# Attention steps regrouped on TensorE, expert routing lists built on two engines, weight splits placed after the first gathers

## What was changed

In each body the transposes of the finished output move from slot 2 to slot 1, the projection of queries and keys from slot 3 to slot 2, and `turn` 1 from slot 4 to slot 3; slots 4 and 7 then have nothing beside. VectorE takes its copy of the output's transposes (psM1) ahead of that of the attention rows (psM0). In the starting steps the clearing of psO comes right behind the last addition to V, and ScalarE does one small Exp ahead of the bodies. In the routing ScalarE makes four of the eight `isrow` columns of a chunk, by a Square of the difference and a Relu of 1 minus that; the first weights' `low` and the first `low_x` come behind part of the gate factors' arithmetic (`kept`), the differences `dif` come ahead of them, and ScalarE does the exponential of `dif` and a small Silu ahead of the first `high_x`. Declarations of buffers and semaphores are left out below.

```diff
...
 TILES_B = BLOCKS * RC
 LIST = 8
 LISTS = 2 * NT // LIST
+ROWS_ACT = 4
 GC = 16
 GROUP = 2 * NT // GC
 ROUND = 1.5 * 2.0 ** 23
...
                                          scale=SCALE).then_inc(b_exp, 1)
             for w in STEPS_A:
                 start(w)
+            act.wait_ge(setup, 3)
+            nc.scalar.activation(warm[:], eps[:], ACT.Exp)
             for w in ALL:
                 body(w)
                 if w.b == BODIES - TPB:
...
                     if w.s == 0:
                         dve.wait_ge(s_w, 16 * 5)
                     add_v(w.proj)
+                if w.proj == TPB:
+                    dve.wait_ge(a_v, TPB + 1)
+                    for n in range(2):
+                        ins = nc.vector.memset(psO[n][:], 0.0)
+                    ins.then_inc(o_zero, 1)
                 if w.norm is not None:
                     low_qk(w.norm)
                 if w.proj is not None:
...
                 if 3 <= w.b < B + 3:
                     gates(w.b - 3, 1)
                 split_group(1)
-                if c is not None:
-                    dve.wait_ge(c_at_ps, c + 1)
-                    nc.vector.tensor_copy(aT[:].rearrange("p k t -> p (k t)"), psM[0][:, 0:D]).then_inc(c_at, 1)
                 if o is not None:
                     bat, quad, side = o // (2 * QUADS), o % QUADS, o // QUADS % 2
                     back = psM[1][:].rearrange("p (t h d) -> p t h d", t=QUAD, h=QUAD)
...
                             "p t (h d) -> p t h d", h=QUAD),
                         back[:, :, :, 0:HD], orec[:].rearrange("p t (h a) -> p t h a", a=1).to_broadcast([P, QUAD, QUAD, HD]),
                         ALU.mult).then_inc(o_at, 1)
+                if c is not None:
+                    dve.wait_ge(c_at_ps, c + 1)
+                    nc.vector.tensor_copy(aT[:].rearrange("p k t -> p (k t)"), psM[0][:, 0:D]).then_inc(c_at, 1)
                 split_group(2)
                 if w.rope is not None:
                     squares(w.rope)
...
                 if w.s == 2:
                     mod_rows()
                 start(w)
-            dve.wait_ge(a_v, TPB + 1)
-            for n in range(2):
-                ins = nc.vector.memset(psO[n][:], 0.0)
-            ins.then_inc(o_zero, 1)
             for w in ALL:
                 body(w)
             d = LAST - 1
...
                     turn(w.turn, 0)
                 if m == 1 and t is not None:
                     project_v(t)
+                if m == 1 and o is not None:
+                    out = bank(1, o_at, o + 1)
+                    pe.wait_ge(o_copy, o + 1)
+                    for n in range(QUAD):
+                        mm = nc.tensor.transpose(out[:, n * P:(n + 1) * P], OT[:, o % 2, n * P:(n + 1) * P], idn[:])
+                    mm.then_inc(o_ps, 1)
                 if m == 2 and c is not None:
                     out = bank(0, c_at, c + 1)
                     pe.wait_ge(o_at, 2 * QUADS * (c // TPB) + (c % TPB // QUAD + 1) * QUADS)
                     for k in range(KD):
                         mm = nc.tensor.transpose(out[:, k * P:(k + 1) * P], AT[:, c // TPB % 2, c % TPB, k * P:(k + 1) * P], idn[:])
                     mm.then_inc(c_at_ps, 1)
-                if m == 2 and o is not None:
-                    out = bank(1, o_at, o + 1)
-                    pe.wait_ge(o_copy, o + 1)
-                    for n in range(QUAD):
-                        mm = nc.tensor.transpose(out[:, n * P:(n + 1) * P], OT[:, o % 2, n * P:(n + 1) * P], idn[:])
-                    mm.then_inc(o_ps, 1)
-                if m == 3 and t is not None:
+                if m == 2 and t is not None:
                     project_qk(t)
                 if m == 3 and c is not None:
                     pe.wait_ge(c_at, c + 1)
...
                         mm = nc.tensor.matmul(out[:, 0:D], aT[:, k, :], wog[:, c // TPB, k, :],
                                               start=(k == 0), stop=(k == KD - 1))
                     mm.then_inc(c_proj, 1)
-                if m in (4, 5, 6) and w.turn is not None:
-                    turn(w.turn, m - 3)
+                if m in (3, 5, 6) and w.turn is not None:
+                    turn(w.turn, (3, 5, 6).index(m) + 1)
                 if m == 5 and d is not None:
                     pe.wait_ge(c_h2, 2 * d + 2)
                     out = bank(0, c_h2T, d + 1)
...
                     ins = nc.scalar.activation(yr[:, v, r, :], psY[v][:, r, :], ACT.Copy, scale=mrow[:, v, r:r + 1])
                 ins.then_inc(m_y, 1)
 
+
+            act.wait_ge(l_place, 1)
+            for c in range(LISTS):
+                if c >= 2:
+                    act.wait_ge(l_sum, c - 1)
+                for k in range(ROWS_ACT):
+                    n, t = (c * LIST + k) // NT, (c * LIST + k) % NT
+                    ins = nc.scalar.activation(away[:, c % 2, k, :], K.upto16[:], ACT.Square, bias=nplace[:, n, t:t + 1])
+                ins.then_inc(l_away, 1)
+                act.wait_ge(l_away, c + 1)
+                nc.scalar.activation(isrow[:, c % 2, 0:ROWS_ACT, :], away[:, c % 2, :, :], ACT.Relu, bias=cnt[:, 65:66], scale=-1.0).then_inc(l_row_act, 1)
+
             for n in range(W2):
                 high(0, 0, n)
-            high_x(0, 0)
             act.wait_ge(r_dif, 1)
             nc.scalar.activation(dif[:], dif[:], ACT.Exp).then_inc(r_exp, 1)
+            nc.scalar.activation(warm[:], cnt[:, 0:1], ACT.Silu)
+            high_x(0, 0)
 
             def body(u, i, more):
                 for p in range(STEPS_E):
...
             link(nc.vector.tensor_scalar(tileb[:], posf[:], 1.0 / P, -0.5 + 0.5 / P, ALU.mult, ALU.add))
             link(nc.vector.tensor_scalar(tileb[:], tileb[:], ROUND, None, ALU.add))
             link(nc.vector.tensor_scalar(tileb[:], tileb[:], -ROUND, None, ALU.add))
-            link(nc.vector.scalar_tensor_tensor(out=placeb[:], in0=tileb[:], scalar=-float(P), in1=posf[:], op0=ALU.mult, op1=ALU.add))
+            link(nc.vector.scalar_tensor_tensor(out=nplace[:], in0=tileb[:], scalar=float(P), in1=posf[:], op0=ALU.mult, op1=ALU.subtract))
+            nc.vector.scalar_tensor_tensor(out=placeb[:], in0=tileb[:], scalar=-float(P), in1=posf[:], op0=ALU.mult, op1=ALU.add).then_inc(l_place, 1)
+            dve.wait_ge(l_place, 1)
 
 
             for c in range(LISTS):
...
                     dve.wait_ge(l_sum, c - 1)
                 for k in range(LIST):
                     n, t = (c * LIST + k) // NT, (c * LIST + k) % NT
-                    nc.vector.tensor_scalar(isrow[:, c % 2, k, :], K.upto16[:], placeb[:, n, t:t + 1], None, ALU.is_equal)
+                    if k >= ROWS_ACT:
+                        nc.vector.tensor_scalar(isrow[:, c % 2, k, :], K.upto16[:], placeb[:, n, t:t + 1], None, ALU.is_equal)
                     g = (c * LIST + k) % GC
                     ins = nc.vector.tensor_scalar(token[:, c % 2, k, :], K.upto16[:, 0:TILES_B], tileb[:, n, t:t + 1],
                                                   K.token16[:, g:g + 1], ALU.is_equal, ALU.mult)
...
                 dve.wait_ge(m_xh, i + 1)
                 nc.vector.tensor_tensor(xl[:, u, :, :], psX[:], xh[:, u, :, :], ALU.subtract).then_inc(m_xT, 1)
 
-            for n in range(W2):
-                low(0, 0, n)
-            low_x(0, 0)
-            nc.vector.tensor_copy(come[:, 0, :], lists[:, 0, 2 * RC:3 * RC]).then_inc(l_come, 1)
-
             for n in range(2):
-                src = (LG, lg2)[n]
+                ins = nc.vector.tensor_tensor(dif[:, n, :, :], (LG, lg2)[n][:], over(val[:, n, :]), ALU.subtract)
+            ins.then_inc(r_dif, 1)
+
+            def kept(n):
                 link(nc.vector.scalar_tensor_tensor(out=tmp[:], in0=LG[:], scalar=-1.0, in1=LG[:], op0=ALU.mult, op1=ALU.max))
                 link(nc.vector.tensor_tensor(tmp[:], tmp[:], over(val[:, n, :]), ALU.max))
                 link(nc.vector.tensor_tensor(keep[:, n, :, :], over(val[:, n, :]), LG[:], ALU.subtract))
                 link(nc.vector.scalar_tensor_tensor(out=keep[:, n, :, :], in0=tmp[:], scalar=2.0 * JITTER, in1=keep[:, n, :, :],
                                                     op0=ALU.mult, op1=ALU.is_ge))
-                ins = nc.vector.tensor_tensor(dif[:, n, :, :], src[:], over(val[:, n, :]), ALU.subtract)
-            ins.then_inc(r_dif, 1)
-
+
+            kept(0)
 
             link(nc.vector.scalar_tensor_tensor(out=come_f, in0=no, scalar=float(B * S), in1=come_f, op0=ALU.mult, op1=ALU.add))
             link(nc.vector.tensor_copy(lists[:, 2, 0:TILES_B], come_f))
+            for n in range(W2):
+                low(0, 0, n)
+            low_x(0, 0)
+            nc.vector.tensor_copy(come[:, 0, :], lists[:, 0, 2 * RC:3 * RC]).then_inc(l_come, 1)
+            kept(1)
+
+
             link(nc.vector.tensor_scalar(fac, row, 1.0 / P, -0.5 + 0.5 / P, ALU.mult, ALU.add))
             link(nc.vector.tensor_scalar(fac, fac, ROUND, None, ALU.add))
             link(nc.vector.tensor_scalar(fac, fac, -ROUND, None, ALU.add))
...
```

(8 more changed lines are left out.)

## What the kernel has to compute

```python
def reference(x, qkv_w, qkv_b, out_w, out_b, gate_w, w1, w2, w3, c, wmod):
    mod = (silu(c) @ wmod).reshape(4, 6, 1, 256)
    sa, ca, ga, sb, cb, gb = (mod[:, i] for i in range(6))
    ga, gb = (sign(g) * max(abs(g), 0.25) for g in (ga, gb))
    h = layernorm(x) * (1 + ca) + sa
    q, k, v = split_heads(h @ qkv_w.T + qkv_b)
    q, k = unit(rotate(q)), unit(rotate(k))
    attn = softmax(q @ k.T * 16 ** -0.5) @ v
    x = x + ga * (attn @ out_w.T + out_b)
    h = layernorm(x) * (1 + cb) + sb
    logits = h @ gate_w                       # 4096 tokens x 8 experts
    mult, sel = sparse_mixer_top2(logits)     # two experts and factors per token
    y = sum over the two experts e of mult * ((silu(h @ w1[e]) * (h @ w3[e])) @ w2[e])
    return x + gb * y
```

## Baseline

| | us |
|---|---|
| median of the timed runs | 1475.59 |
| lowest to highest of them | 1474.73 to 1476.72 |
| the profiled execution | 1474.35 |
| its span in the trace | 1472.4 |
| TensorE busy | 1313.4 (89%) |
| VectorE busy | 979.1 (67%) |
| ScalarE busy | 981.4 (67%) |
| GpSimd busy | 816.9 (55%) |

### Profiler output for the unedited kernel

How to read it: one execution, slowest core, us unless ns; L and a number is a source line. 1 busy time by engine, 2 the same in 40 slices (tenths; PEclk the granted TensorE clock), 3 DMA queues, 4 the chain that set the end, 5 groups by cost and what they waited for, 6 DMA issues and landing times. The chain is left out here.

```text
span 1472.4 us, 32436 instructions
## 1 busy us (share of the span) xinstructions
PE 1313.4 (89%) x12357; PEld 879.0 (60%) x12357; DVE 979.1 (67%) x1861; ACT 981.4 (67%) x1150; POOL 816.9 (55%) x744
## 2 busy tenths in 40 slices
PE   6569999999999999999724899999999999999990
PEld 3333344444444443333413788888888888888880
DVE  5865676666666664222486787787778777777865
ACT  2568787777777777999312567666766767676650
POOL 4646667677676774111202566665666666566631
PEclk9979999999999999999856999999999999999995
DMA  3003100001000000000163566766776777677716
GB/s 120 19 15 105 66 23 30 23 27 30 27 30 23 26 23 20 25 23 26 58 236 137 195 207 225 247 213 207 243 239 209 222 238 228 202 239 243 214 32 228
DMA packets 118613, 181.98 MB, mean 124 GB/s; under 512 B 11812, under 2 KB 94628, under 8 KB 118520
## 3 DMA queue, kind: packets, MB, share of 16 engines
q1 hardware_dynamic: 101016, 161.99, 31.9%
q0 software_dynamic: 17504, 18.71, 6.3%
HBM read 155.44 MB, written 27.05 MB: 124 GB/s over the span
## 5 line engine op out<-in xcount | busy, mean ns | idle before, releaser
L455 ACT ACTIVATE EX<-psS 128x1024 f32<-128x1024 f32 x512 | 501.8, 1025 | 116.6 <-PE psS L921 113.1
L1610 PE MATMUL psG<-xh,wh 128*128 128x256 f16 x1248 | 342.4, 274 | 6.7 <-DVE wl L1463 5.3
L1610 PE MATMUL psG<-xh,wl 128*128 128x256 f16 x1248 | 342.4, 274 | 0.0
L1610 PE MATMUL psG<-xl,wh 128*128 128x256 f16 x1248 | 342.3, 274 | 0.0
L949 PE MATMUL psO<-EX,V 128*17 128x256 f32 x4096 | 272.1, 384 | 0.0
L1463 DVE SCALAR_TENSOR_TENSOR wl<-wf,wh 128x2048 f16<-128x2048 f32 x117 | 266.7, 2280 | 0.0
L1284 ACT ACTIVATE wh<-wf 128x2048 f16<-128x2048 f32 x117 | 224.1, 1915 | 33.8 <-DMA wf<-w 33.8
L921 PE MATMUL psS<-QT,KT 64*128 64x512 f16 x1024 | 194.8, 389 | 13.1 <-ACT EX L455 6.0
L1310 ACT ACTIVATE sg<-psG 128x512 f32<-128x512 f32 x156 | 93.1, 597 | 163.8 <-PE psG L1610 163.8
L1594 PE MATMUL psY<-wh,hh 128*128 128x256 f16 x624 | 170.9, 274 | 2.3 <-ACT yr L1297 2.3
L1594 PE MATMUL psY<-wl,hh 128*128 128x256 f16 x624 | 170.9, 274 | 0.0
(11 more groups left out here) (231 smaller groups left out, 1879.9 us busy)
## 6 DMA issues: line engine op xcount, KB each, us to landing
wf<-w SPq DMA_DIRECT2D x117, 1024.0 KB, 7.1
xA<-x SPq DMA_DIRECT2D x32, 128.0 KB, 2.0
sum_dram<-zero SPq DMA_DIRECT2D x4, 1024.0 KB, 4.8
X<-x_dram SPq DMA_DIRECT2D x1, 4096.0 KB, 15.5
wf<-sum_dram SPq DMA_DIRECT2D x8, 512.0 KB, 7.3
y<-X SPq DMA_DIRECT2D x8, 512.0 KB, 5.5
xC<-x SPq DMA_DIRECT2D x28, 128.0 KB, 2.2
x_dram<-x SPq DMA_DIRECT2D x28, 128.0 KB, 1.7
```

Of the source, the lines that this page charges most:

```text
L455: nc.scalar.activation(EX[:, n % EXN, :], psS[n % 2][:].rearrange("p h q -> p (h q)"), ACT.Exp, scale=SCALE).then_inc(b_exp, 1)
L1610: mm = nc.tensor.matmul(psG[p % 2][:, g, n, :], (wh, wl)[a][:, u, n, k * F + f * P:k * F + (f + 1) * P], (xh, xl)[b][:, u, k, :], start=(k ...
```

## Timing with the edit

Run time went down by 1.6%.

The changed kernel takes 1452.51 us (median of 4 runs, 1451.68 to 1453.42) against 1475.99 us before (4 runs), a ratio of 0.9842 with a 95% interval of 0.9825 to 0.9859: 23.5 us less. The forecast was 1457 us, range 1449 to 1467.

What follows compares the result with a forecast made beforehand. It took TensorE to bound the bodies and expert blocks, and VectorE the routing's chunks; 8 us (bodies), 3 (start) and 8 (routing) make 19 us off 1475.6, hence 1457 us, range 1449 to 1467.

Steps and rivals of the forecast that it cites:

- The start: Starting steps: psO cleared earlier releases the scores about 3 us sooner, with ScalarE's table loaded meanwhile; 3 us less.
- The bodies: 23 bodies: the chain to the copy of KT starts and ends 0.35 us earlier; 8 us less, at most 14.
- The lists of rows: Routing: four of sixteen operations leave VectorE, 0.55 us off a chunk's 2.99 us; 4.4 us over eight chunks.
- The first gather: Routing: with the splits behind, GpSimd's gate and descriptors ahead of the first gather take some 4 us less.
- Behind the first product: Expert blocks: bound by TensorE, they keep the 8 us won in the routing; no further gain claimed.
- The exponentials as the strongest risk: 32 bodies: nearly empty slots make TensorE wait 0.7 us each, 22 us, ending about 1479 us; slower given 0.04.

## Looking back

### Why the prediction was right, and which of its steps missed

The kernel went from 1475.99 to 1452.51 us. The main cause is the expert part: with its changes alone the kernel took 1462.4 us, 13.2 us less, of which 10.3 us lie between the first routing operation and the first expert product (56.99 us before, 46.65 in the changed kernel). The regrouped bodies alone took 6.2 us off (1469.5 us). The rest is the start.

- **The start, forecast 3 us for an earlier clearing of psO and a table load out of the way: right.** The first product with V begins at 93.6 us on average in three traces with the earlier clearing and the warm Exp, and at 97.0 us in five without them, 3.4 us. No run changed the start alone; nothing else in the change comes ahead of it. TensorE no longer waits 4.91 us for the cleared psO, and the 1.28 us of table load run beside the first scores. That the two profiled executions differ by 2.1 us only has a cause ahead of the change: in the one after, a projection ended 1.2 us later at 18 us.
- **The bodies, forecast 8 us as 23 bodies of 0.35 us each, by a chain (sums of squares, GpSimd's inverse root, norm, copy of KT) that starts and ends earlier: the chain was right, the step incomplete, and the sum in part luck.** The stretch of the bodies fell by 8.0 us and TensorE's wait for the copy of KT from 14.0 to 6.3 us. But the prediction put it all on the output's reciprocal and product being done before the sums of squares. That part alone left the later bodies at 20.36 us, since VectorE was still in the copy of the second turn when the root ended. The second turn (the second of four rounds of transposes of queries and keys) a slot earlier, alone, gave 0.1 us a body and lost it to a bank that the projection still held. Together they gave bodies of 20.06 to 20.08 us. So a later body gained 0.29 us. About half of the gain came elsewhere: the first five bodies, which have no output projection, fell from 98.2 to 94.0 us in sum (from inverse root to inverse root), because there the sums of squares moved up by a slot. The average wait of 0.6 us from which the prediction started was made of 1.3 us in the early bodies and 0.3 us in the later ones. In a later body the wait itself fell only from 0.29 to 0.18 us: TensorE's own work, which the prediction took as unchanged, became shorter as well, by an estimated 0.2 us (busy 19.69 of 20 us at a body of 20.36 us, 19.79 of 20 at 20.07).
- **Nothing was forecast behind the bodies; 2.3 us were lost there.** The new order, output's transposes first, has no scores to hide behind once the last body is over, and TensorE waits 0.91 and 1.01 us for VectorE's two copies, where it waited 0.54 us before. With the output's transposes alone moved this stretch was 1.3 us longer, at a granted clock of 0.88 over the work behind the last body (0.87 before). The other 1.0 us goes with a lower clock, 0.78; with the bodies' change alone the clock was 0.69 and the stretch 3.3 us longer. The five traces with the new order took 28.4 to 30.4 us there and the three with the old one 25.5 to 27.1; whether the new order brings the lower clock with it is not shown.
- **The lists of rows, forecast 0.55 us a chunk from four of sixteen operations moved to ScalarE: right.** A chunk went from 2.99 to 2.34 us, 0.65 us less; first routing operation to the first row list went from 43.2 to 38.3 us, 4.9 in place of 4.4.
- **The first gather, forecast some 4 us off GpSimd's gate and descriptors: right for these, and one of two causes was missing.** Gate and descriptors (the small addition ahead of the gather, and the writing of its address lists) took 3.22 us in place of 6.72, 3.5 us less. But gate to transposes fell from 11.06 to 5.53 us, because the transfer behind them became 2.0 us shorter too. With the splits put back ahead it was 11.78 us, and with the splits ahead but the weight reloads held it was 8.71 us. So one part is GpSimd held up by VectorE (gate 2.23 for 0.37 us, first descriptors 3.03 for 1.19 us), and the other is the rows' transfer: it ends 2.0 us behind the last descriptor when the reloads that the splits set free are held, and 5.1 us behind it when they run. The Trainium skill, page "SBUF — State Buffer", section "SBUF: two separate sides", has VectorE and GpSimd share a port pair that one instruction holds to its end, also against a VectorE operation with two SBUF inputs when GpSimd's reads SBUF. The trace agrees: the split has two SBUF inputs, and the gate, an addition on one column in SBUF, ended 0.1 us behind the end of the first split.
- **Behind the first product the prediction saw no gain; it was 2.6 us.** That the expert blocks keep what is won ahead of them was true, and too little; that TensorE bounds them did not hold for the first block: ScalarE's first Silu stood behind the exponential of `dif` and a table load, 6.33 us from the first product. With both moved into the wait for the gather it comes after 4.1 us, and ScalarE, which sets the pace of the first block (Silus 2.8 us apart in both kernels), is ahead by the difference, 2.2 us. This part is not the granted clock: the run with the bodies' change alone, whose clock rose to 1.00 (2.4 GHz) 2.9 us behind the first product, about as early as in the changed kernel (2.6 us), has its first Silu at 6.33 us and its end 677.9 us behind the first product all the same (677.7 before). Another 0.6 us arises between the fourth and the fifth Silu, where the clock averaged 0.88 in the traces with the new expert part and 0.76 in those with the old one; what brings that about is not shown. Of the 2.8 us together 2.6 are left at the end. The table load took 1.28 us; the page "ScalarE: Activation LUTs" of the Trainium skill, section "What ACT_TABLE_LOAD costs", has 1283 ns for it, which the trace bears out.
- **The exponentials as the strongest risk** did not come about: TensorE waits 2.2 us for them, 2.3 before. A slot with nothing beside did no harm here. The sum of this other way was wrong as well: 22 us more and 11 us less from start and routing give 1487 us, and 1479 only if the bodies' 8 us are taken off too.

The forecast sum was 19 us, the measured one 23.5 by the medians and 20.8 by the two traces, of which the one after carries the late start of 1.2 us; the parts measured one by one (13.2, 6.2 and 3.4 us) give 22.8. Over the forecast are the stretch behind the first product (2.6 us), the gather and the lists (2.3 us together); below it the stretch behind the bodies (2.3 us).

### What to carry to other kernels

When a wait ends a chain that runs over several engines, look at each joint of the chain for a second operation that is due at the same time: here, in the later bodies, the earlier sums were worth nothing until the copy queued ahead of the norm was moved too, and that move gave 0.1 us a body and lost it again until the bank it needs was free. Before you multiply a mean wait by a number of rounds, look at a round of each kind: 0.6 us was 1.3 us in some bodies and 0.3 us in most. Ahead of a latency-bound transfer put only what it needs; long work of VectorE that could follow it holds up GpSimd's descriptors, and also starts loads that contend with the transfer. In such a gap do the one-time work of ScalarE, table loads above all, that the first real block would otherwise wait for.

### What the runs showed of the hardware

- A GpSimd addition on 128x1 took 0.37 us beside VectorE's short 128x256 operations, and 2.23 us beside one of 128x2048 with two SBUF inputs, ending with it; descriptor generation for 128 rows took 0.96 us with VectorE idle and 3.03 us beside a long one. Beside short operations of 128x256 it took 0.97 us in one run and 1.19 us in the changed kernel; what makes that difference is not shown.
- Two gathers of 128 rows were in place 2.0 us after the end of their last descriptors with the weight reloads held, and 5.1 us after it with two loads of 1 MB issued ahead.
- Behind the last body the same TensorE work in the old order took 27.13 us at a granted clock of 0.87 and 25.46 us at 1.00, the clock taken over its first 12 to 13 us; 0.50 and 1.00 are the levels of 1.2 and 2.4 GHz.
- The power of a 128x32 tile took GpSimd 5.44 us, as against 1.04 us for a product on 128x512, and is the longest link of the bodies' chain.
